# New orders of the engines' work in the second, the middle and the last batch of an attention and expert kernel

**Profile.** One profiled execution on the slowest core, in us unless ns is written; L12 is line 12 of the kernel. 1 busy time (PEld: TensorE's weight loads), 2 busy tenths in 40 slices (PEclk: granted clock), 3 DMA queues, 4 the chain that ended last, 5 costly groups with the idle time before them and its releaser, 6 DMA issues.

```text
span 631.3 us, 13350 instructions
## 1 busy us (share of the span) xinstructions
PE 609.8 (97%) x4339; PEld 557.4 (88%) x4339; DVE 460.7 (73%) x1425; ACT 405.6 (64%) x647; POOL 344.0 (54%) x347
## 2 busy tenths in 40 slices
PE   7898999998999999999999999999999999999997
PEld 6686988887998988878899999999999999999997
DVE  7868799899989898997833676665565554452697
ACT  3697787876888876766465757565565656465451
POOL 5450705867475757677662666565555655566000
PEclk8999999998999999999999999999999999999999
DMA  7500000011010111111752565656666666611892
GB/s 283 199 30 1 2 1 15 31 34 35 27 39 31 35 35 39 39 44 48 257 173 64 181 197 177 201 182 206 186 204 191 186 192 188 192 63 29 310 394 104
DMA packets 30031, 76.46 MB, mean 121 GB/s; under 512 B 7142, under 2 KB 11646, under 8 KB 29856
## 3 DMA queue, kind: packets, MB, share of 16 engines
q1 hardware_dynamic: 20624, 58.49, 28.5%
q0 software_dynamic: 8640, 16.93, 8.0%
q10 hardware_dynamic: 720, 0.47, 0.2%
HBM read 53.53 MB, written 23.24 MB: 122 GB/s over the span
## 4 chain that ended last, share of the span: by engine, by line
PE 67%; DVE 19%; POOL 7%; issue 4%; ACT 3%; DVEq 0%; POOLq 0%
PE value L2053 25%; PE score L1839 9%; PE score L1841 9%; PE score L1840 9%; PE value L1867 8%; POOL rows_x L622 4%; DVE work L1237 4%; PE misc L2053 2%; PE value L2102 2%; DVE rows_all L1259 2%; DVE stats L1120 2%; DVE rows_all L1224 1%; DVE rows_all L1246 1%; PE misc L1880 1%; POOL rstd L602 1%
## 5 line engine op out<-in xcount | busy, mean ns | idle before, releaser
L816 POOL DMA_INDIRECT rows_z<-tile_y,tags x138 | 140.2, 1016 | 100.8 <-DVE tile_y L1659 36.9
L1867 PEld LDWEIGHTS value<-w_ring,work 128*128 128x128 f32 x768 | 90.5, 193 | 4.0 <-ACT work L874 1.3
L1839 PE MATMUL score<-h_hi,h_lo 128*128 128x512 f32 (+1 forms) x252 | 93.7, 372 | 0.1
L1867 PE MATMUL value<-w_ring,work 128*128 128x129 f32 x768 | 92.9, 277 | 0.9 <-ACT work L874 0.7
L872 ACT ACTIVATE work<-work 128x1024 f32<-128x1024 f32 x64 | 67.2, 1051 | 36.2 <-DVE work L1237 36.0
L903 ACT ACTIVATE work<-score,w_ring 128x512 f32<-128x512 f32 (+1 forms) x96 | 53.1, 615 | 55.7 <-PE score L1841 54.2
L1841 PE MATMUL score<-h_hi,h_lo 128*128 128x512 f32 (+1 forms) x252 | 88.6, 352 | 0.0
L622 POOL DMA_INDIRECT rows_x<-work,slot x64 | 64.3, 1005 | 41.0 <-issue 15.2
L1237 DVE TENSOR_TENSOR work<-score,lw 128x1024 f32<-128x1024 f32 x64 | 76.6, 1215 | 2.3 <-PE score L1841 1.7
L1840 PE MATMUL score<-h_hi,h_lo 128*128 128x512 f32 (+1 forms) x220 | 75.8, 345 | 0.0
L2053 PE MATMUL value<-w_ring,work 128*128 128x128 f32 x640 | 75.4, 275 | 0.0
(11 more groups left out here) (282 smaller groups left out, 1237.1 us busy)
## 6 DMA issues: line engine op xcount, KB each, us to landing
w_ring<-packs SPq DMA_DIRECT2D x24, 578.0 KB, 3.8
rows_all<-packs SPq DMA_DIRECT2D x23, 578.0 KB, 3.9
lw<-rows_x SPq DMA_DIRECT2D x24, 260.0 KB, 3.6
res<-x SPq DMA_DIRECT2D x8, 512.0 KB, 6.3
h_t<-rows_z SPq DMA_DIRECT2D x3, 1024.0 KB, 11.6
mod<-mod_rows SPq DMA_DIRECT2D x1, 2560.0 KB, 8.7
rows_z<-tile_y,tags POOLq DMA_INDIRECT x142
rows_all<-rows_z SPq DMA_DIRECT2D x2, 1024.0 KB, 13.0
```

The lines of the kernel that those rows point to most:

```text
L816: nc.gpsimd.indirect_dma_start(rows_z[:, :], bass.IndirectOffsetOnAxis(ap=tags[pos][:, k, 0:1].bitcast(I32), axis=0), tile_y[par][:, k, :] ...
L1839: nc.tensor.matmul(out, a_lo, b_hi, start=True, stop=False)
L1867: ins = nc.tensor.matmul(value[:, s // 3, c0:c0 + D + 1], prob[:, t % 4, s * P:(s + 1) * P], normal[b % 3][:, t, :], start=(t == 0 and s % ...
```

**Starting point.**

| | before |
|---|---|
| time, median of 3 runs | 633.71 us (633.38 to 636.4) |
| the profiled execution's own time | 633.09 us |
| its span in the trace | 631.3 us |
| TensorE matmuls busy (PE) | 609.8 us, 97% of the span |
| VectorE busy (DVE) | 460.7 us, 73% |
| ScalarE busy (ACT) | 405.6 us, 64% |
| GpSimd busy (POOL) | 344.0 us, 54% |

**Reference program.**

```python
# x: (8, 1024, 128); six modulation rows per batch come from c
h = layernorm(x) * (1 + ca) + sa
# attention, per batch
w = exp(tanh((h @ W + b) @ h.T * lw))        # lw = 1/|s - t|, 0 on the diagonal
w = w * (1 - eye); w = w / (w.sum(-1) + 1e-7)
x = x + ga * (w @ h)
h = layernorm(x) * (1 + cb) + sb
# experts, per token: the best 2 of 8, and one shared expert
top_w = softmax(top2(h @ Wg))
y = sum(top_w[e] * (relu(h @ W1[e] + b1[e]) @ W2[e] + b2[e]) for e in top2)
x = x + gb * (y + relu(h @ Ws1 + bs1) @ Ws2 + bs2)
```

**Patch.** In the second batch, the middle ones (2 to 6) and the last, pieces of the lists change places. On VectorE of the middle batches the first two weighings and the first `split_h` go ahead of `count_chosen`, and each later weighing moves up by a piece or two. On TensorE both transposes of h and tile 2 of the scores go ahead of the ranks, which now wait for the second half of the transposes to be taken out of `misc`; the first queries wait for the ranks to be read; tile 5 goes ahead of the second queries. In the second batch `attend` goes ahead of the first `split_h`, and `weigh` of tile 2 ahead of `scale_attended`; ScalarE takes tile 0 before a part of the normalising. In the last batch tile 2 goes ahead of the ranks, and `values` of tile 5 is cut in two, with the second transpose of h2 between the halves.

```diff
--- before.py
+++ after.py
@@ -948,8 +948,8 @@
             def second_batch(b, par):
                 transposed(b + 1, 1 - par, 0)
                 transposed(b + 1, 1 - par, 1)
+                weights(b, 0)
                 normalise(b + 2, 0, 2)
-                weights(b, 0)
                 queries(b + 1, 1 - par, 0)
                 weights(b, 1)
                 queries(b + 1, 1 - par, 1)
@@ -1405,14 +1405,14 @@
                 shift_1(3, 4)
                 moments_1(4)
                 weigh(b, 0)
-                split_h(b + 1, 1 - par, 0)
                 attend(b - 1)
                 weigh(b, 1)
+                split_h(b + 1, 1 - par, 0)
+                weigh(b, 2)
                 scale_attended(b - 1)
                 split_h(b + 1, 1 - par, 1)
                 split_q(b + 1, 1 - par, 0)
                 add_attended(b - 1)
-                weigh(b, 2)
                 moments_2(b - 1)
                 split_q(b + 1, 1 - par, 1)
                 weigh(b, 3)
@@ -1432,27 +1432,27 @@
                     return second_batch(b, par)
                 if b == B - 1:
                     return last_batch(b)
+                weigh(b, 0)
+                weigh(b, 1)
+                split_h(b + 1, 1 - par, 0)
                 if exists(b - 2):
                     count_chosen(b - 2, route_chain[b - 2])
-                weigh(b, 0)
-                weigh(b, 1)
                 attend(b - 1)
                 if exists(b - 2):
                     take_ranks(b - 2)
+                weigh(b, 2)
                 scale_attended(b - 1)
-                split_h(b + 1, 1 - par, 0)
-                weigh(b, 2)
                 add_attended(b - 1)
+                weigh(b, 3)
                 moments_2(b - 1)
                 split_h(b + 1, 1 - par, 1)
-                weigh(b, 3)
                 split_q(b + 1, 1 - par, 0)
+                weigh(b, 4)
                 normalise_2(b - 1)
-                weigh(b, 4)
                 split_q(b + 1, 1 - par, 1)
+                weigh(b, 5)
                 if exists(b - 2):
                     assign(b - 2)
-                weigh(b, 5)
                 if b > 2:
                     rows_for_experts(b - 1)
                 weigh(b, 6)
@@ -1829,8 +1829,8 @@
                     pe.wait_ge(ln1_xhat, b + 1)
                 if half and bank is misc:
                     pe.wait_ge(ht_ready, 2 * b + 1)
-                if exists(b - 3):
-                    pe.wait_ge(rank_used if half else logits_ready, b - 2)
+                if exists(b - 3) and not half:
+                    pe.wait_ge(logits_ready, b - 2)
                 misc_rows(normal[b % 3], half, bank).then_inc(ht_ps_ready, 1)
 
             def product(out, left, right):
@@ -1857,16 +1857,17 @@
                     ins = product(score[:, 2 * (t % 2) + half, :], (h_hi[par][:, keys], h_lo[par][:, keys]), (q_hi[par][:, at], q_lo[par][:, at]))
                 ins.then_inc(score_ready, 1)
 
-            def values(b, par, t):
+            def values(b, par, t, s0=0, s1=G):
                 pe.wait_ge(exp_done, G * b + t + 1)
                 if t == 0:
                     wait(pe, value_used, b)
-                for s in range(G):
+                for s in range(s0, s1):
                     c0 = (s % 3) * (D + 1)
 
                     ins = nc.tensor.matmul(value[:, s // 3, c0:c0 + D + 1], prob[:, t % 4, s * P:(s + 1) * P], normal[b % 3][:, t, :],
                                            start=(t == 0 and s % 3 == 0), stop=(t == G - 1), skip_group_check=True)
-                ins.then_inc(value_step, 1)
+                if s1 == G:
+                    ins.then_inc(value_step, 1)
 
             def transpose_h2(b, half, bank=misc, rows=xhat2):
                 pe.wait_ge(ln2_xhat, b + 1)
@@ -1916,8 +1917,8 @@
                 scores(b, par, 0)
                 values(b - 1, 1 - par, 7)
                 scores(b, par, 1)
+                scores(b, par, 2)
                 ranks(b - 2)
-                scores(b, par, 2)
                 scores(b, par, 3)
                 scores(b, par, 4)
                 values(b, par, 0)
@@ -1930,8 +1931,9 @@
                 scores(b, par, 7)
                 pe.wait_ge(rank_used, b - 1)
                 transpose_h2(b - 1, 0)
-                values(b, par, 5)
+                values(b, par, 5, 0, G // 2)
                 transpose_h2(b - 1, 1)
+                values(b, par, 5, G // 2, G)
                 gate_logits(b - 1)
 
             def second_batch(b, par):
@@ -1973,20 +1975,22 @@
                 pe.wait_ge(qt_ready, 2 * b + 2)
                 transpose_h(b + 1, 0)
                 values(b - 1, 1 - par, 6)
+                transpose_h(b + 1, 1)
                 values(b - 1, 1 - par, 7)
+                scores(b, par, 2)
                 if exists(b - 2):
-                    pe.wait_ge(ht_ready, 2 * b + 3)
+                    pe.wait_ge(ht_ready, 2 * b + 4)
                     ranks(b - 2)
-                scores(b, par, 2)
-                transpose_h(b + 1, 1)
+                scores(b, par, 3)
                 values(b, par, 0)
-                scores(b, par, 3)
+                if exists(b - 2):
+                    pe.wait_ge(rank_used, b - 1)
                 queries(b + 1, 1 - par, 0)
                 scores(b, par, 4)
                 values(b, par, 1)
                 values(b, par, 2)
+                scores(b, par, 5)
                 queries(b + 1, 1 - par, 1)
-                scores(b, par, 5)
                 values(b, par, 3)
                 scores(b, par, 6)
                 pe.wait_ge(qt_ready, 2 * b + 4)
```

**Forecast.** TensorE was taken to set the pace of the attention stage, losing time to order, not work. Of 9.1 us of reachable waits two thirds, 6.1 us, were to be won: 633.7 - 6.1 = 627.6 us, range 623.5 to 631.5.

**After the run.** Run time stayed within half a per cent, up by 0.39%.

The kernel takes 636.89 us (median of 32 runs, 635.25 to 638.68), against 633.96 us before: a ratio of 1.0039 (1.003 to 1.0047). It is slower, by 2.9 us. The profiled execution of the new order took 635.65 us, with a span of 633.9 us.

A forecast was written before the change was run, and what follows sets the result against it.

The forecast's parts named there:

- the waits of TensorE before, 9.1 us: TensorE between 50 and 320 us: waits the change can reach, 3.2 for weighings, 3.0 in the ranks, 2.9 at second queries.
- two thirds: Share of the 9.1 us of TensorE waits expected to be won: 6.1 us, since not all comes back.
- two weighings and a split later: Middle batches: the count ends later by these pieces, so part of the 3.0 us stays as a wait in the ranks.
- 3.0 us of waits in the ranks: TensorE between 50 and 320 us, waiting in the ranks for the count of chosen experts; only part was to stay.
- the 2.9 us at the second queries: TensorE's waits in the second half of the queries for the first half's split, between 50 and 320 us; counted as reachable.
- strongest way to a slower kernel: Five middle batches: later count adds about 2 us to each ranks wait, against 6.1 won; about 637 us. Over 0.5% slower: 0.07.
- TensorE's waits for weighings: Between 50 and 320 us, TensorE waited 3.2 us for a weighing that frees a score bank; counted as reachable.
- the 1.24 us counted: Second batch, score tile 4: TensorE's wait for a weighing placed after attention's scaling and adding; the weighing now comes before.

**Why the prediction was wrong.**

The prediction was 627.6 us, faster, and the kernel became 2.9 us slower, 636.89.

- **The main cause.** In the middle batches the new order moves VectorE's small instructions under `add_shift`, a 2.4 us addition on GpSimd that nobody touched. A mask of 64 elements a partition, 0.22 us long elsewhere, took 3.06 and 3.07 us in batches 5 and 6, a split of h 2.56 instead of 0.68 in batch 4, and an addition of 8 elements 1.73 instead of 0.16 in batch 3. The masks and the addition ended within 0.1 us of `add_shift`'s end, the split 0.56 us after it. TensorE then waited 2.22, 1.66 and 1.68 us for the count of chosen experts in batches 4, 5 and 6, and 1.70 us at the second queries of batch 3. With `add_shift` of batches 3 to 6 moved to where VectorE weighs scores, and everything else as changed, the kernel took 629.15 us, 7.7 less than in the new order; with `add_shift` cut to an eighth, and the rest of the shift left out, it took 626.73.
- **The trace agrees with the Trainium skill.** "SBUF — State Buffer", section "Who interferes with whom", says that a VectorE instruction with two inputs in SBUF contends with a GpSimd instruction that reads SBUF, and that what they share is an exclusive lock, so that one of them stands still while the other holds it. The mask and the split have two such inputs and stood still; the weighings take one input from PSUM and kept their 1.2 us (2.35 us for two under `add_shift`). Which of the two waits, the page leaves to which began first; here the mask is recorded 0.58 us ahead of `add_shift` (182.41 and 182.99), longer than the 0.22 us that it needs, and still waited. The recorded starts do not explain that, and it stays open.
- **The step that failed.** The sum took the waits of TensorE before, 9.1 us, and kept two thirds, on the ground that the count would end "two weighings and a split later" and only part of the 3.0 us of waits in the ranks would stay. They grew to 6.1 us, and the 2.9 us at the second queries became 3.2. Moving the count and the split was taken as moving work of fixed length; their length depends on what GpSimd does at that moment. The trace before held the sign: in batch 4 the count's three sums took 3.65 us instead of 0.74, with `add_shift` at 150.08 to 152.44 across them, and the ranks waited 0.81 us for them. That was one of only three waits in the 3.0 us, and the only one in a middle batch: the others were 1.08 us in the last batch and 1.11 behind it, at 306.58. So the middle batches had little to win in the ranks and much to lose.
- **The other side was named, with another cause.** The prediction's strongest way to a slower kernel was a wait of 2 us more in the ranks of five batches, and about 637 us (633.7 + 10 - 6.1 gives 637.6). That the measured 636.89 is close to it is in part luck: such waits came in three batches and not in five. And it put them down to the order alone, and there it was wrong: with `add_shift` short, the same order is 3.3 us faster than the old one (626.73 against 629.98).
- **What was right.** The reordering does remove waits. Up to batch 5 the new order was 3.4 us ahead, TensorE's waits for weighings fell from 3.2 to 1.5 us, and with `add_shift` moved away batches 5 and 6 take 30.8 us instead of 31.9. In the second batch the gain was smaller than the 1.24 us counted, since the second queries, ahead of tile 4, now wait 0.98 us. With the orders of the second and the last batch alone the kernel is faster, at a ratio of 0.9963.
- **The clock adds to the loss.** In the profiled executions TensorE's granted clock averaged 0.989 against 0.995. By an estimate from these means, 0.006 x 634 = 3.8 us more were lost to the lower of the two levels (1.2 for 2.4 GHz). That is as much as the whole lag of 2.9 us. Runs with the same mean clock of 0.989, though from different comparisons, tell the two apart: the new order took 635.25 to 635.93 us (seven runs), the kernel before 635.19 and 635.31 (two), and the new order with `add_shift` moved 629.69 (one). So at an equal clock the meeting costs some 6 us, which is about what the reordering wins, and by these few runs the lag that was measured goes with the lower clock. The low stretches began behind waits of 1.68, 0.53 and 0.80 us. Only the first of these is a wait that the meeting made. The other two are waits for an exponential around the last batch, and the kernel with `add_shift` cut has them too (1.83 and 0.79 us). Why waits of 2.22 and 1.66 us were not followed by a low stretch, and one of 0.53 was, stays open.

**What to carry to other kernels.**

Before an instruction is moved, look at what every other engine does at the time where it will land, and first of all at GpSimd if a VectorE instruction reads two operands from SBUF. Such instructions were not the only ones held here: a cast with one input took 1.59 us instead of 0.20 under `add_shift` in the last batch of the kernel before. A short instruction that is many times its usual length in one place of a trace is such a meeting, and it counts as busy time, not as a wait. Put long GpSimd work beside VectorE work that reads PSUM, and tie it there with a semaphore: a place that is free today by chance is lost with the next reordering.

**What the runs showed that was not expected.**

- A stall can be passed on. With the count put ahead of the weighings again, the split of h took it in batches 5 and 6 (2.40 and 3.17 us). That cost little there, and the two batches became 1.8 us shorter each; but in batch 4 the count itself met `add_shift`, TensorE waited 2.61 us for a weighing, the batch became 3.7 us longer, and the kernel stayed at 635.3 us.
- The order before with `add_shift` cut to an eighth is itself 3.7 us faster than the kernel before (629.98 against 633.7). The old order paid for the same meeting in batches 4 and 7, whose stretches became 2.5 and 0.9 us shorter; batch 3 became 1.1 us shorter too, and no instruction held by `add_shift` is seen there that explains it.
- When the middle batches run without these waits, the last one gives part of it back. With `add_shift` of batches 3 to 6 moved, TensorE came to it early and waited 1.22 us for an exponential; the batch took 37.5 us at a mean clock of 0.86, against 31.9 before. With `add_shift` cut it waited 1.83 us there and took 34.0 us.
